# Half of the query tiles of an attention block transposed by VectorE and by transfers over DRAM

## The chip, the cores and the metric

The kernel runs on one core of a Trainium2 chip. The metric is the device time of one execution in microseconds (us), smaller is better. The core has five engines that run side by side, each in the order of its own instructions: PE (TensorE, matrix products), DVE (VectorE), ACT (ScalarE), POOL (GpSimd) and SP (SyncE, which here only issues DMA transfers). They meet through semaphores. SBUF is the working memory with 128 partitions, PSUM takes what PE writes, DRAM holds inputs, outputs and scratch tensors.

## The reference

The input is 16 images of 512 channels and 32 x 32 = 1024 positions. What is computed for each image:

```python
h = group_norm(x, 32 groups) * norm_w + norm_b
qkv = einsum('nchw,oc->nohw', h, qkv_w) + qkv_b
q, k, v = split(qkv, 3, axis=1)              # each 8 heads x 64 x 1024
attn = softmax(einsum('nhds,nhdt->nhst', q, k) * 64 ** -0.5, axis=-1)
out = einsum('nhst,nhdt->nhds', attn, v)
out = einsum('nchw,oc->nohw', out, proj_w) + proj_b
return out + x
```

The work of the attention is per image and head: scores of 1024 queries against 1024 keys, an exponential, and the product of the probabilities P (1024 x 1024) with V.

## The kernel before, in words

**Precision.** PE multiplies in a 32-bit format that keeps fewer bits than fp32 (fp32r). So factors are split into a rounded part hi and the rest lo, and a product is made of two or three passes: h, w and a (the normed input, the weights, the attention's result) have hi and lo, K has hi and lo, V has hi and lo side by side in its 128 columns, and P has hi and lo (`pt_hi`, `pt_lo`).

**Tiles and slots.** Two heads are a pair P; there are 4 pairs an image and 64 in all. A pair has 16 query tiles of 128 queries (8 a head). Every engine walks the same list of slots: slot i of pair P is query tile i, and 64 slots (q = 0 to 63) make an image. `over_images` runs the first and the last image as straight code and those between in a loop. In slot i PE does, in this order:
- the scores of tile i+2 (`scores`, L570: 4 matmuls of 128x512 into half of `ps_s`), after waiting for the exponential of tile i;
- the transposes of tile i (`transpose_p`, L557: 8 matmuls against the identity, 128x128 each, `prob` into `ps_t`), since the product with V needs keys on the partitions;
- in an even slot the product with V of the two tiles before (`pv_group`, L587: 8 key tiles x hi and lo, 16 matmuls of 128x256 into `ps_o`), and in some of them two transposes of V;
- in an odd slot a "fill" (`three_passes`, L503: 12 matmuls of 128x512 into `ps_f`), a chunk of the QKV projection of a later pair or of the output projection of the image before. All 32 odd slots of an image have one.

The other engines serve this. DVE: `max_tile` (L802) takes the negated maximum of each query of tile i+2 from `ps_s`; `pt_lo_tile` (L808) forms P lo of tile i = `ps_t` - `pt_hi` in two halves; `o_add` (L822) in odd slots adds the two halves of the last product into `U`; then what is due of `v_lo`, the residual (`proj_out`), the statistics. ACT: `exp_tile` (L682) makes `prob` of tile i+1; `pt_hi_tile` (L691) rounds the transposed tile i into `pt_hi`, two halves; `o_copy` (L715, L717) in odd slots; `qkv32` (L703) empties the fill bank `ps_f` in the slot after the fill, and PE waits for that before its next fill (`take_fill_bank`). POOL splits K and Q into hi and lo (`split_kq`, L1036 and L1042: four instructions), divides U by the sums of the softmax (`divide_pair`, L1050), and forms a lo and h lo (L1055, L1023). SP issues the DMAs in slot order: weights (`load_w`, L333), copies of K and Q to the other half of the partitions (`copy_k`, `move_q`), the reciprocals over DRAM (`spread_r`, L352 to L355, with a wait for the write between), and the residual in and out.

**Which slot does what** is set by the tables at the top (`QKV_SLOTS`, `VT_SLOTS`, `PROJ_SLOTS`, ...). There is no scheduler; each engine's order is the order of its `body`. `prob`, `ps_s`, `pt_hi` and `pt_lo` have two buffers, `ps_t` and each of the halves of `ps_o` one.

## Time and profile before

| | us |
|---|---|
| three runs | 4383.85, 4382.60, 4383.14 |
| median of the runs | 4383.14 |
| profiled execution, span from first to last instruction | 4379.0 |
| PE busy with matmuls | 4322.7 (99%) |
| PE weight loads (PEld) | 3818.0 (87%) |
| DVE busy | 3138.6 (72%) |
| ACT busy | 2902.3 (66%) |
| POOL busy | 1658.9 (38%) |
| DMA, mean busy share of the 16 engines on the kernel's queue | 29.8% for 396.59 MB |
| granted TensorE clock over the span | 1.000 |

The span is that of one profiled execution. The timed runs lie 3.6 to 4.9 us above it; that is what lies around the span. "Busy" of PE is the time in which at least one matmul is in flight. Idle time of an engine is put down to what released it. The slices of the span are alike from the second on: the kernel is in one steady pattern for 64 pairs.

### The profile page before, as it was taken

What the parts mean: (1) busy time and instruction counts of PE and PEld (TensorE: products, weight loads), DVE (VectorE), ACT (ScalarE), POOL (GpSimd) and SP (SyncE); (2) the same over time, 40 slices, a digit from 0 to 9 for tenths busy, and PEclk for the clock granted to TensorE, in tenths of its full rate; (3) what the DMA queues carried; (4) which work ended last, traced back from release to release, by engine and by line L of the source; (5) the groups of instructions that cost most, each with busy time, mean ns of one, the idle gap of its engine ahead of it and who ended that gap; (6) DMA issues with size and microseconds to landing.
All of it is one profiled execution on the core that took longest, in us unless ns stands there. A gap on an engine that the chain in (4) does not pass through costs nothing.

```text
span 4379.0 us, 81526 instructions
## 1 busy us (share of the span) xinstructions
PE 4322.7 (99%) x27264; PEld 3818.0 (87%) x27264; DVE 3138.6 (72%) x4544; ACT 2902.3 (66%) x5393; POOL 1658.9 (38%) x1226
## 2 busy tenths in 40 slices
PE   7999999999999999999999999999999999999999
PEld 6888888888888888888888888888888888888888
DVE  7777777677776767767777676777777767677666
ACT  5676666666666666666666666666666666666665
POOL 2343433334333333433344333443334333343331
PEclk9999999999999999999999999999999999999999
DMA  6213232332323223232232332323323232232223
GB/s 201 82 51 92 88 104 83 90 92 83 107 78 93 88 85 104 78 102 85 87 95 87 93 92 83 97 85 93 96 80 100 85 102 80 87 98 87 73 83 102
DMA packets 168207, 402.28 MB, mean 92 GB/s; under 512 B 21969, under 2 KB 31441, under 8 KB 167761
## 3 DMA queue, kind: packets, MB, share of 16 engines
q1 hardware_dynamic: 167760, 396.59, 29.8%
q8 instruction: 249, 4.08, 0.4%
q14 instruction: 198, 1.61, 0.1%
HBM read 253.37 MB, written 42.47 MB: 68 GB/s over the span
## 4 chain that ended last, share of the span: by engine, by line
PE 95%; DVE 3%; issue 1%; ACT 0%; DMA 0%; POOL 0%; DVEq 0%; SPq 0%; POOLq 0%
PE ps_f L503 30%; PE ps_o L587 22%; PE ps_s L570 21%; PE ps_t L557 20%; PE ps_o L547 1%; DVE pt_lo L808 1%; DVE nmax L802 0%; DVE gn_a L888 0%; DVE gn_c L890 0%; DVE gvar L886 0%; PE ps_s L653 0%; DVE gvar L884 0%; PE ps_s L503 0%; PE ps_o L594 0%; DMA R<-x 0%
## 5 line engine op out<-in xcount | busy, mean ns | idle before, releaser
L802 DVE TENSOR_REDUCE nmax<-ps_s 128x1 f32<-128x1024 f32 x1024 | 1253.1, 1224 | 1156.9 <-PE ps_s L570 1120.0
L691 ACT CAST pt_hi<-ps_t 128x512 fp32r<-128x512 f32 x2048 | 1103.6, 590 | 1307.1 <-PE ps_t L557 1305.9
L808 DVE TENSOR_TENSOR pt_lo<-ps_t,pt_hi 128x512 fp32r<-128x512 f32 x2048 | 1310.0, 681 | 8.3 <-ACT pt_hi L691 4.6
L682 ACT ACTIVATE prob<-ps_s,nmax 128x1024 f32<-128x1024 f32 x1024 | 1152.4, 1125 | 90.6 <-DVE nmax L802 60.6
L570 PE MATMUL ps_s<-K,Q 128*128 128x512 f32 x4096 | 1140.1, 400 | 7.2 <-issue 5.3
L557 PEld LDWEIGHTS ps_t<-ident,prob 128*128 128x128 f32 x8192 | 952.7, 140 | 169.4 <-DVE pt_lo L808 37.2
L557 PE MATMUL ps_t<-ident,prob 128*128 128x128 f32 x8192 | 1068.6, 273 | 16.6 <-DVE pt_lo L808 15.1
L587 PE MATMUL ps_o<-pt_hi,V 128*128 128x256 f32 x4096 | 1044.3, 293 | 3.2 <-DVE U L822 2.1
L503 PE MATMUL ps_f<-h_hi,w_ring 128*128 128x512 f32 x3024 | 1034.1, 403 | 0.8 <-issue 0.8
L587 PE MATMUL ps_o<-pt_lo,V 128*128 128x256 f32 x4096 | 1002.0, 283 | 0.0
L570 PEld LDWEIGHTS ps_s<-K,Q 128*128 128x128 f32 x4096 | 730.8, 189 | 137.1 <-issue 10.7
L587 PEld LDWEIGHTS ps_o<-pt_hi,V 128*128 128x128 f32 x4096 | 781.9, 191 | 5.6 <-issue 2.3
L587 PEld LDWEIGHTS ps_o<-pt_lo,V 128*128 128x128 f32 x4096 | 783.9, 191 | 0.0
L503 PEld LDWEIGHTS ps_f<-h_hi,w_ring 128*128 128x128 f32 x3024 | 568.3, 188 | 111.6 <-issue 1.0
L503 PE MATMUL ps_f<-h_lo,w_ring 128*128 128x512 f32 x1512 | 589.8, 390 | 0.0
L1036 POOL TENSOR_TENSOR Q<-kq,one 64x512 fp32r<-64x512 f32 x256 | 267.2, 1044 | 693.1 <-ACT kq L703 683.3
L1036 POOL TENSOR_TENSOR K<-kq,one 64x512 fp32r<-64x512 f32 x252 | 263.4, 1045 | 488.1 <-ACT kq L703 480.8
L1055 POOL TENSOR_TENSOR a_lo<-U,a_hi 128x1024 fp32r<-128x1024 f32 x64 | 152.8, 2387 | 637.1 <-ACT a_hi L722 634.8
L1050 POOL TENSOR_TENSOR U<-U,R 128x1024 f32<-128x1024 f32 x64 | 153.2, 2393 | 516.4 <-DMA R<-r_scr 512.9
L1042 POOL TENSOR_TENSOR kq<-kq,Q 64x512 f32<-64x512 f32 x256 | 335.0, 1308 | 17.5
L1042 POOL TENSOR_TENSOR K<-kq,K 64x512 fp32r<-64x512 f32 x252 | 326.8, 1297 | 17.2
L503 PEld LDWEIGHTS ps_f<-h_lo,w_ring 128*128 128x128 f32 x1512 | 285.6, 189 | 49.6
(96 smaller groups left out, 2853.4 us busy)
## 6 DMA issues: line engine op xcount, KB each, us to landing
w_ring<-w_scr SPq DMA_DIRECT2D x251, 512.0 KB, 3.6
K<-K SPq DMA_DIRECT2D x256, 256.0 KB, 3.7
x_t<-x SPq DMA_DIRECT2D x64, 512.0 KB, 4.5
Q<-kq SPq DMA_DIRECT2D x256, 128.0 KB, 2.3
R<-r_scr SPq DMA_DIRECT2D x128, 256.0 KB, 3.8
res<-x SPq DMA_DIRECT2D x120, 256.0 KB, 3.3
out<-res SPq DMA_DIRECT2D x120, 256.0 KB, 2.0
U<-x SPq DMA_DIRECT2D x16, 512.0 KB, 5.3
```

Of the source, the lines that this page charges most:

```text
L503: last = nc.tensor.matmul(bank, w(wh, k), mov[:, k, cols], start=(j == 0), stop=(j == len(steps) - 1))
L557: last = nc.tensor.transpose(ps_t[:, cols], prob[:, i % 2, cols], ident[:])
L570: last = nc.tensor.matmul(ps_s[:, i % 2, half * HALF:(half + 1) * HALF], Q[:, par, hd, t * P128:(t + 1) * P128], K[:, par, hd, hl, half * ...
L587: last = nc.tensor.matmul(ps_o[:, 0:GW], V[:, par, t, g // 4, :], pt[:, g % 2, t, :], start=(t == 0 and j == 0), stop=(t == ST - 1 and j = ...
L682: nc.scalar.activation(prob[:, i % 2, :], ps_s[:, i % 2, :], ACT.Exp, bias=nmax[:, i % 2:i % 2 + 1], accum_out=rsum[:, par, i:i + 1]).then ...
L691: nc.scalar.copy(pt_half(pt_hi, i, half), ps_t_half(half)).then_inc(pt_hi_done, 1)
L802: nc.vector.tensor_reduce(nmax[:, i % 2:i % 2 + 1], ps_s[:, i % 2, :], AX, ALU.max, negate=True).then_inc(max_done, 1)
L808: nc.vector.tensor_tensor(pt_half(pt_lo, i, half), ps_t_half(half), as32(pt_half(pt_hi, i, half)), ALU.subtract).then_inc(pt_lo_done, 1)
L1036: ins = nc.gpsimd.tensor_tensor(hi[hd], kq32[rows[hd], half, :], one[rows[hd], :].broadcast_to((D, HALF)), ALU.mult)
L1042: ins = nc.gpsimd.tensor_tensor(lo, kq32[rows[hd], half, :], hi[hd].bitcast(fp32), ALU.subtract)
L1050: nc.gpsimd.tensor_tensor(U[:, p, :], U[:, p, :], R[:], ALU.mult).then_inc(mul_done, 1)
L1055: nc.gpsimd.tensor_tensor(a_lo[:, p, :], U[:, p, :], a_hi[:, p, :].bitcast(fp32), ALU.subtract).then_inc(a_lo_done, 1)
```

## The change

Of every four query tiles the first two (i % 4 = 0, 1; "array tiles") are handled as before. The last two (i % 4 = 2, 3; `by_moves`; "moved tiles") no longer go through PE's transposes. For them

- `scores` reads the keys in another order (`by_quads`: runs of 32 columns), so that blocks come to lie where they are wanted;
- `turn_tile`: DVE transposes `prob` in place, in 32x32 blocks (one instruction of 128x1024);
- `write_turned`: SP writes the turned tile, 512 KB, to the DRAM tensor `p_scr` (128 partitions x 4 runs of 1 KB);
- `read_turned`: SP reads two tiles back in four DMAs, each onto 32 partitions (32 x 4 runs of 2 KB, 256 KB), into `pt_lo`;
- `moved_hi`: ACT rounds `pt_lo` into `pt_hi`, `moved_lo`: DVE subtracts, `pt_lo` = `pt_lo` - `pt_hi`, each in two halves of 128x1024 with both operands in SBUF.

The product of a moved group (two tiles) comes later: at the start of its fourth slot after, that is in slots 8, 12, and 0 and 4 of the next pair (`product_at`). So products are made in the order 5 and 7 of the pair before, then 0, 1, 2, ... The moved group always uses buffer 1 of `pt_hi` and `pt_lo`, the array groups buffer 0. New waits: ACT's exponential of an array tile waits until the write of the moved tile that used the same buffer of `prob` has landed (`p_out`); the reads wait for the product that freed the buffer; PE, in a product of a moved group, waits ahead of the last key tile for the next group's second write to have landed. `copy_k` and `move_q` are issued two slots later (4 after the fill instead of 2), the last image-quarter's QKV slots begin at 49 instead of 45, and some other slots move.

What moves on DVE. Two slots of the loop's body, slots 22 and 23 (tiles 6 and 7 of the second pair); `pt_lo` twice is P lo, `U` the sum of a product, `V` the lo part of V. Before:

```order
L802 TENSOR_REDUCE nmax<-ps_s 128x1
L807 ISA
L808 TENSOR_TENSOR pt_lo<-ps_t,pt_hi 128x4x128
L807 REGISTER_ALU
L808 TENSOR_TENSOR pt_lo<-ps_t,pt_hi 128x4x128
L801 REGISTER_ALU
L802 TENSOR_REDUCE nmax<-ps_s 128x1
L807 ISA
L808 TENSOR_TENSOR pt_lo<-ps_t,pt_hi 128x4x128
L807 REGISTER_ALU
L808 TENSOR_TENSOR pt_lo<-ps_t,pt_hi 128x4x128
...
L822 TENSOR_TENSOR U<-ps_o,o_tmp 64x256
```

The same two slots of the changed kernel (with its own line numbers):

```order
L922 STREAM_TRANSPOSE prob<-prob 128x1024
L909 REGISTER_ALU
L910 TENSOR_REDUCE nmax<-ps_s 128x1
L922 STREAM_TRANSPOSE prob<-prob 128x1024
L909 REGISTER_ALU
L910 TENSOR_REDUCE nmax<-ps_s 128x1
L928 TENSOR_TENSOR pt_lo<-pt_lo,pt_hi 128x8x128 x2
L1099 REGISTER_ALU
L946 TENSOR_TENSOR U<-ps_o,o_tmp 64x256
```

The four subtractions of two tiles are gone; a block transpose stands ahead of each maximum, and the two larger subtractions of the group before stand in the second slot, between its maximum and the sum of the product.

What moves on ACT, in a moved tile's even slot that follows a QKV fill. In the row names `prob` is the exponential, `kq` the emptied fill bank. Before:

```order
L682 ACTIVATE prob,rsum<-ps_s,nmax 128x1024
L688 ISA
L691 CAST pt_hi<-ps_t 128x4x128
L688 REGISTER_ALU
L691 CAST pt_hi<-ps_t 128x4x128
L698 REGISTER_ALU
L703 ACTIVATE kq<-ps_f,b_qkv 128x512
```

Now:

```order
L774 ACTIVATE prob,rsum<-ps_s,nmax 128x1024
L791 CAST pt_hi<-pt_lo 128x8x128 x2
L798 ISA
L800 REGISTER_ALU
L803 ACTIVATE kq<-ps_f,b_qkv 128x512
```

The rounding of P hi now reads what the DMA has brought into `pt_lo`, and the emptying of the fill bank stands behind it.

What moves on SP, around the slots 2 to 4 of a pair, where `spread_r` has its place. Before:

```order
L339 DMA K<-K 64x2x512
L340 DMA K<-K 64x2x512
L352 DMA r_scr<-rT 16x128
L353 REGISTER_ALU
L354 DMA R<-r_scr 64x1024
L355 DMA R<-r_scr 64x1024
L296 REGISTER_ALU
L333 DMA w_ring<-w_scr 128x1024
```

Now:

```order
L414 DMA p_scr<-prob 128x4x256
L405 DMA r_scr<-rT 16x128
L406 REGISTER_ALU
L407 DMA R<-r_scr 64x1024
L408 DMA R<-r_scr 64x1024
L413 REGISTER_ALU
L414 DMA p_scr<-prob 128x4x256
L390 REGISTER_ALU
L392 DMA K<-K 64x2x512
L393 DMA K<-K 64x2x512
L349 REGISTER_ALU
L386 DMA w_ring<-w_scr 128x1024
```

The write of tile 3 stands behind the whole of `spread_r` with its wait. The diff, cut to its core:

```diff
-QKV_SLOTS = [b + 2 * c for b in (1, 13, 29, 45) for c in range(CHUNKS)]
+QKV_SLOTS = [b + 2 * c for b in (1, 13, 29, 49) for c in range(CHUNKS)]
...
+def by_moves(i):
+    return i % 4 >= 2
...
+def product_at(s):
+    if s % 4 == 2:
+        return 0, s // 4 * 2
+    return (-1, 5 + s // 2) if s < 8 else (0, s // 2 - 3)
...
+            def write_turned(P, i):
+                k = i // 4
+                sp.wait_ge(turned, P * TURNED + 2 * k + i % 2 + 1)
+                sp.dma_start(p_scr[k, :, :, i % 2, :].rearrange("j p f -> p j f"),
+                             prob[:, i % 2, :].rearrange("p (j f) -> p j f", j=QUADS)).then_inc(p_out[i % 2], 16)
+
+            def read_turned(k, pv):
+                if pv is None:
+                    sp.wait_ge(p_out[1], 16)
+                else:
+                    sp.wait_ge(pv_done, pv)
+                for j in range(QUADS):
+                    sp.dma_start(pt_lo[j * SQ:(j + 1) * SQ, 1].rearrange("p t s -> p (t s)")
+                                 .rearrange("p (a f) -> p a f", a=QUADS).bitcast(fp32),
+                                 p_scr[k, j].rearrange("(a p) x f -> p a (x f)", p=SQ)).then_inc(pt_in[j], 16)
...
                 for q in range(PAIRS * TILES):
                     p, i = q // TILES, q % TILES
                     P = n * PAIRS + p
+                    if by_moves(i):
+                        write_turned(P, i)
...
-                    if (j := qkv_at(q - 2, has_next)) is not None:
+                    if (j := qkv_at(q - 4, has_next)) is not None:
...
+                    if i % 4 == 0 and i > 0:
+                        read_turned(i // 4 - 1, None if at_first(P) and i == 4 else product_count(P, i))
+                    if i == 0 and (p > 0 or has_prev):
+                        read_turned(3, product_count(P, 0))
...
+                        keys = K[:, par, hd, hl, half * HALF:(half + 1) * HALF]
+                        if by_moves(i):
+                            keys = by_quads(K[:, par, hd, hl, :], half)
...
                 for t in range(ST):
+                    if g % 2 == 1 and t % (ST // 2) == 0:
+                        pe.wait_ge(moved_lo_done, 2 * moved_group(P, 2 * g) + 1 + t // (ST // 2))
+                    if g % 2 == 1 and t == ST - 1 and not (isinstance(count, int) and count == PAIRS * N_IMG * GRP):
+                        pe.wait_ge(p_out[1], 16 * moved_group(P, 2 * g) + 32)
...
-                    transpose_p(P, i)
+                    if not by_moves(i):
+                        transpose_p(P, i)
+                    if i % 2 == 0:
+                        back, g = product_at(i)
+                        if back == 0 or p > 0 or has_prev:
+                            pv_group(P + back, (p + back) % 2, g, product_count(P, i))
...
+                if not by_moves(i) and not (at_first(P) and i < 2):
+                    act.wait_ge(p_out[i % 2], 16 * moved_group(P, i))
...
+            def moved_hi(P, k, pv):
+                for j in range(QUADS):
+                    act.wait_ge(pt_in[j], 16 * (P * TURNED // 2 + k + 1))
+                if pv is not None:
+                    act.wait_ge(pv_done, pv)
+                for half in range(2):
+                    nc.scalar.copy(moved_half(pt_hi, half), moved_half(pt_lo, half).bitcast(fp32)).then_inc(moved_hi_done, 1)
...
-                    pt_hi_tile(P, i)
+                    if not by_moves(i):
+                        pt_hi_tile(P, i)
+                    elif i % 2 == 0 and i > 2:
+                        moved_hi(P, i // 4 - 1, None if at_first(P) and i == 6 else product_count(P, i - 2))
...
+            def turn_tile(P, i):
+                dve.wait_ge(exp_done, P * TILES + i + 1)
+                nc.vector.transpose(prob[:, i % 2, :], prob[:, i % 2, :]).then_inc(turned, 1)
+
+            def moved_lo(P, k):
+                for half in range(2):
+                    dve.wait_ge(moved_hi_done, 2 * (P * TURNED // 2 + k) + half + 1)
+                    nc.vector.tensor_tensor(moved_half(pt_lo, half), as32(moved_half(pt_lo, half)),
+                                            as32(moved_half(pt_hi, half)), ALU.subtract).then_inc(moved_lo_done, 1)
...
+                    if by_moves(i):
+                        turn_tile(P, i)
                     if i + 2 < TILES:
                         max_tile(P, i + 2)
...
-                    pt_lo_tile(P, i)
+                    if not by_moves(i):
+                        pt_lo_tile(P, i)
+                    if i % 4 == 3 and i > 3:
+                        moved_lo(P, i // 4 - 1)
+                    elif i == 3 and (p > 0 or has_prev):
+                        moved_lo(P - 1, 3)
...
-                    if i == 4 and (p > 0 or has_prev):
-                        divide_pair(P - 1, (p - 1) % PAIRS)
+                    if i == 5 and (p > 0 or has_prev):
+                        divide_pair(P - 1, (p - 1) % PAIRS, product_count(P, 4))
```

`product_count(P, s)` is the number of products made up to the one of slot s, `array_tiles` and `moved_group` count array tiles and moved groups ahead of one, `moved_half` picks half of the key tiles of a moved group.

## Rows read from the trace of the kernel before

**Rows 1.** The page: busy time of the engines, and the chain that ended last

```profile
PE 4322.7 (99%) x27264; PEld 3818.0 (87%) x27264; DVE 3138.6 (72%) x4544; ACT 2902.3 (66%) x5393; POOL 1658.9 (38%) x1226
...
PE 95%; DVE 3%; issue 1%; ACT 0%; DMA 0%; POOL 0%; DVEq 0%; SPq 0%; POOLq 0%
```

**Rows 2.** Groups by line and shape: busy us, mean ns of one | idle before, releaser

```profile
L808 DVE TENSOR_TENSOR pt_lo<-ps_t,pt_hi 128x512 fp32r<-128x512 f32 x2048 | 1310.0, 681 | 8.3 <-ACT pt_hi L691 4.6
L802 DVE TENSOR_REDUCE nmax<-ps_s 128x1 f32<-128x1024 f32 x1024 | 1253.1, 1224 | 1156.9 <-PE ps_s L570 1120.0 <-issue 33.8
L682 ACT ACTIVATE prob<-ps_s,nmax 128x1024 f32<-128x1024 f32 x1024 | 1152.4, 1125 | 90.6 <-DVE nmax L802 60.6 <-issue 24.0
...
L691 ACT CAST pt_hi<-ps_t 128x512 fp32r<-128x512 f32 x2048 | 1103.6, 590 | 1307.1 <-PE ps_t L557 1305.9
...
L822 DVE TENSOR_TENSOR U<-ps_o,o_tmp 64x256 f32<-64x256 f32 x512 | 215.3, 420 | 12.0 <-ACT o_tmp L717 2.8
...
L703 ACT ACTIVATE kq<-ps_f,b_qkv 128x512 f32<-128x512 f32 x252 | 177.4, 704 | 0.0
...
L722 ACT CAST a_hi<-U 128x1024 fp32r<-128x1024 f32 x64 | 67.6, 1056 | 9.8 <-POOL U L1050 9.4
...
L894 DVE TENSOR_SCALAR U<-U,gn_a,gn_c 128x1024 f32<-128x1024 f32 x16 | 12.8, 797 | 0.0
...
L913 DVE TENSOR_TENSOR h_lo<-x_t,h_hi 128x1024 fp32r<-128x1024 f32 x2 | 2.4, 1222 | 0.4 <-ACT h_hi L728 0.4
```

**Rows 3.** Timeline of two slots: start us, duration us, engine line op

```profile
2200.01 0.76 PEld L570 LDWEIGHTS ps_s<-K,Q 128*128 128x128 f32 x4 [0.97 <-issue]
...
2200.81 1.03 PEld L557 LDWEIGHTS ps_t<-ident,prob 128*128 128x128 f32 x8
...
2201.81 0.19 PEld L587 LDWEIGHTS ps_o<-pt_hi,V 128*128 128x128 f32 x1
...
2203.84 0.77 PEld L570 LDWEIGHTS ps_s<-K,Q 128*128 128x128 f32 x4
...
2205.64 0.19 PEld L503 LDWEIGHTS ps_f<-h_hi,w_ring 128*128 128x128 f32 x1
...
2208.29 0.87 PEld L570 LDWEIGHTS ps_s<-K,Q 128*128 128x128 f32 x4
```

**Rows 4.** Timeline of the first image, POOL, and DVE with two SBUF operands

```profile
68.05 2.49 POOL L1036 TENSOR_TENSOR K<-kq,one 64x512 fp32r<-64x512 f32 x2 [3.07 <-ACT kq L703]
...
68.46 1.18 DVE L907 SCALAR_TENSOR_TENSOR a_hi<-U,a_hi 128x512 fp32r<-128x512 f32 x1 [0.24 <-ACT a_hi L737]
...
76.73 0.69 DVE L907 SCALAR_TENSOR_TENSOR a_hi<-U,a_hi 128x512 fp32r<-128x512 f32 x1 [0.23 <-ACT a_hi L737]
```

**Rows 5.** DMA issues: out<-in, count, KB each, median us to landing

```profile
K<-K SPq DMA_DIRECT2D x256, 256.0 KB, 3.7
...
Q<-kq SPq DMA_DIRECT2D x256, 128.0 KB, 2.3
R<-r_scr SPq DMA_DIRECT2D x128, 256.0 KB, 3.8
...
out<-res SPq DMA_DIRECT2D x120, 256.0 KB, 2.0
...
w_scr<-a_hi SPq DMA_DIRECT2D x8, 512.0 KB, 4.2
...
r_scr<-rT SPq DMA_DIRECT2D x64, 8.0 KB, 3.2
```

**Rows 6.** Windows: PE, PEld, DVE, ACT, POOL busy, granted clock, DMA share, GB/s

```profile
30.00:32.00 2.00, 2.00 (x11) 1.65 (x10) 1.59 (x3) 0.69 (x1) 0.00 (x0) 1.00 1.03 422
...
2405.00:2406.00 1.00, 1.00 (x11) 1.00 (x10) 0.97 (x2) 1.00 (x3) 0.00 (x0) 1.00 0.94 219
```

**Rows 7.** SP: timeline of one copy of K, and its wait in `spread_r`

```profile
2140.51 0.59 SPq L339 DMA_DIRECT2D K<-K  x1
...
SPq L354 <- DMA r_scr<-rT: 128.3, 64, 4.0
```

More of the change, by code:

```diff
@@ L58, with array_tiles, moved_group, product_count @@
 NORM_SLOTS = [31, 33, 35, 41]
-H_SLOTS = [40, 41, 42, 43]
-X_SLOTS = {12: 2, 37: 3}
-A_HI_SLOTS = [0, 1, 2, 8]
+H_SLOTS = [40, 42, 44, 46]
+X_SLOTS = {13: 2, 39: 3}
+A_HI_SLOTS = [0, 3, 8, 9]
 A_HI_SLOTS_LAST = [53, 55, 57]
 PREP_SLOTS = [1, 3, 5, 7, 9, 11, 13, 15]
+SQ = 32
+QUADS = P128 // SQ
+TURNED = TILES // 2
+def by_moves(i):
+    return i % 4 >= 2
+def array_tiles(P, i):
+    return P * ST + i // 4 * 2 + min(i % 4, 2)
+def moved_group(P, s):
+    return P * TURNED // 2 + s // 4
+def product_at(s):
+    if s % 4 == 2:
+        return 0, s // 4 * 2
+    return (-1, 5 + s // 2) if s < 8 else (0, s // 2 - 3)
+def product_count(P, s):
+    return 1 if isinstance(P, int) and P == 0 and s == 2 else P * GRP + s // 2 - 1
 def found(slots, q):
@@ L195, in build @@
         pt_lo_done = sem("pt_lo_done")
+        turned = sem("turned")
         v_lo_done = sem("v_lo_done")
@@ L223, in build @@
         x_in = [sem(f"x_in{i}") for i in range(KT)]
+        p_out = [sem(f"p_out{i}") for i in range(2)]
+        pt_in = [sem(f"pt_in{i}") for i in range(QUADS)]
         r_out = sem("r_out")
@@ L233, in build, with at_first @@
         last_use = BLOCKS * N_IMG - KT - 3
+        def at_first(P):
+            return isinstance(P, int) and P == 0
         def over_images(eng, body):
@@ L251, in pt_half, with by_quads, moved, moved_half @@
             return pt[:, i // 2 % 2, half * ST // 2:(half + 1) * ST // 2, (i % 2) * P128:(i % 2 + 1) * P128]
+        def by_quads(keys, half):
+            return keys.rearrange("p (t j s) -> p j t s", j=QUADS, s=SQ)[:, half * QUADS // 2:(half + 1) * QUADS // 2]
+        def moved(pt, blocks):
+            return pt[:, 1].rearrange("p t s -> p (t s)").rearrange("p (q t s) -> p q t s", q=2 * QUADS, s=SQ)[:, :, blocks, :]
+        def moved_half(pt, half):
+            return moved(pt, slice(half * ST // 2, (half + 1) * ST // 2)).rearrange("p q t s -> p q (t s)")
         def first_bank(c):
@@ L552, in transpose_p @@
                 for half in range(2):
-                    if i > 0 or not (isinstance(P, int) and P == 0):
-                        pe.wait_ge(pt_lo_done, 2 * (P * TILES + i) - 1 + half)
+                    if i > 0 or not at_first(P):
+                        pe.wait_ge(pt_lo_done, 2 * array_tiles(P, i) - 1 + half)
                     for t in range(half * ST // 2, (half + 1) * ST // 2):
@@ L969, in body @@
                         dve.wait_ge(v_hi_done, (n * PAIRS + j[0]) * PIECES + j[1] + 1)
+                    if i % 2 == 1:
+                        if has_next and p == PAIRS - 1 and i == 3:
+                            dve.wait_ge(h_lo_done, KT * (n + 2))
+                        back, g = product_at(i - 1)
+                        if back == 0 or p > 0 or has_prev:
+                            o_add(P + back, (p + back) % PAIRS, g, product_count(P, i - 1))
                     if i == 1 and (p > 0 or has_prev):
-                        o_add(P - 1, (p - 1) % PAIRS, GRP - 1)
                         if not has_prev and p == 1:
```

80 lines of the change are left out of this document (44 added, 36 removed).

## The prediction

> **What bounds the kernel now.** I read the page's busy times first, then the chain that ended last: PE is busy 99% of the span and makes 95% of the chain, DVE 3%, DMA 0% [rows 1]. The groups by line come next: DVE's and ACT's large idle sums (1156.9 us before L802, 1305.9 before L691) are waits for PE, not waits of PE [rows 2]. So the span is the sum of PE's instructions, 4379.0 / 256 = 17.1 us for four slots, and any time taken out of PE counts until another engine or a round trip is late. The timeline of two slots gives the parts [rows 3], by starts of weight loads: scores 0.80 us (2200.01 to 2200.81), transposes 1.00 (to 2201.81), product with its small tail 2.03 (to 2203.84), and an odd slot with its fill 4.45 (2203.84 to 2208.29).
>
> **What goes from PE.** 8 of 16 tiles of 64 pairs lose their transposes: 512 x 1.00 = 512 us. The same slots keep the rest. The reordered reads of K and P are runs of 32 columns; no row shows such a read by PE. Lower bound nothing (as many columns as now); upper bound a scores block that takes twice its 0.80 us, 512 x 0.80 = 410 us. I take nothing, since the count of columns is the same, and leave the upper end to the range. PE's floor for the span is then 4379 - 512 = 3867 us, or 15.1 us for four slots.
>
> **What comes to DVE.** Gone are 1024 of 2048 subtractions, half of the busy 1310.0 us, 655. New are 512 subtractions of 128x1024 with both operands in SBUF; L913 is that operation, 1.222 us [rows 2], together 626. New are 512 block transposes of 128x1024; the trace has none. Bounds: 0.80 (L894, one operand in SBUF, the fastest pass over this shape) and 2.45 (two passes at L802's 1.224). I take 1.22, one pass, as L802 and L913 both need: 625. DVE goes from 3138.6 to 3735 us. For this price alone the Trainium skill has a number, in "VectorE: DVE Perf Modes", The three transpose paths: 311 ns for 128x128 in bf16; an estimate from it, with 896 more columns at that page's clock, is 1.24 us, which would change the sum by 10 us; no run here shows it.
>
> **A price that the busy times hide: a shared port.** L907 is a DVE instruction of 512 columns with two SBUF operands. Alone it takes 0.69 us; beside POOL's L1036 it takes 1.18, and POOL's pair 2.49 [rows 4]. So 0.49 us more for 512 columns, and 1.0 more for each of the new 1024-column subtractions while POOL works. The old subtractions read one operand from PSUM and have kept their mean of 0.68 beside POOL all the time. ACT empties the fill of slot A1 (names below) at about 12 us of the period, POOL's split (two of about 1.2 and two of about 1.3 us, two engines of half height after one another) runs from 12.8 to about 17.9, and the new subtractions begin at 13.6. K and Q chunks fall in such a slot in 8 of an image's 16 periods. There the two subtractions take 4.4 us, not 2.45.
>
> **The period laid out.** Call the four slots A0, A1 (array tiles), M2, M3 (moved). PE starts them at 0, 3.9, 8.5 and 11.4, and the next A0 at 15.1. Hand-overs are about 0.2 (brackets in [rows 4]). Four returns must be in time.
>
> (1) The sum of the product. DVE in M2: turn 8.5 to 9.7, maximum to 10.9. In M3: turn to 12.1; the maximum needs the scores (11.4 + 0.8 + 0.2), to 13.6; the two subtractions to 16.05, `o_add` (0.42 [rows 2]) to 16.5. PE's next product needs it at 15.1 + 1.8 = 16.9. In time by 0.4. Beside POOL it is 18.4 and a hand-over: PE waits 1.6 us, in 128 periods: 205 us.
>
> (2) The read. SP issues four DMAs when PE has ended the product of A0, 3.9. An issue takes 0.59 [rows 7], so the last goes out 1.8 later and lands 3.7 to 3.8 after that, as K and R pieces of 256 KB do [rows 5]: 5.6. By bandwidth 1 MB takes 2.5 us at the 422 GB/s of large writes to DRAM and 4.8 at the 219 of the copies of K [rows 6]; with the 2.0 us of a small landing that is 4.5 to 6.8. ACT then needs two roundings of 1.056 (L722) and 0.704 for `qkv32` (L703) [rows 2], behind which PE's fill in M3 waits, due at 12.2. So the read may take 12.2 - 2.1 - 0.7 - 0.1 - 3.9 = 5.4. I take 5.7: a wait of 0.3, in the other 128 periods (in the first it goes into the 1.6): 38 us.
>
> (3) The write. Turned at 9.7, landed after about 3.3 (256 KB take 2.0, 512 KB behind others 4.2 [rows 5]), 13.0; the exponential of A0 waits for it, 1.125 [rows 2] and a hand-over to 14.4; due 15.1. In time by 0.7, nothing added; at a landing of 4.2 it would be 0.2 late.
>
> (4) `spread_r`. In slot 2 SP writes the reciprocals behind 512 KB, waits (2.0 us in the mean, up to 4.0 [rows 7]; landing 3.2 [rows 5]), issues two reads of 256 KB, and only then the write of tile 3. That goes out at about 15.2 instead of 12.5 and lands at about 19.2; the exponential of tile 5 waits for it until 20.5, when PE wanted it at 19.0. 1.5, less what (1) or (2) gave already, 1.2: 64 x 1.2 = 77 us. PE's own wait ahead of its last key tile (18.6) hides in the same stall.
>
> Queued behind those waits: on ACT the exponential and `qkv32`, on SP all DMAs of later slots. One of these counts: Q's first half is moved in slots 13 and 61, behind the 1 MB read of the slot before, and wanted one slot later. It lands some 6 us after the read starts (5.6, and Q's 128 KB), against 4.5 of the slot: 1.5 x 31 = 46 us. What else is done once an image in these slots (statistics, a hi, h hi, each about a microsecond, mostly covered) I put at 1 us an image, 15.
>
> DMA as a whole is no bound: 396.59 MB take 29.8%; 537 MB more at that rate add 40% of 4379 us, 80% of the new span at worst, less at the rates of [rows 6]. ACT loses 1024 x 0.590 and gains 512 x 1.056: nothing.
>
> **Sum.** 3867 + 205 + 38 + 77 + 46 + 15 = 4248 us for the span. The median of the runs shown lies 4.1 above the profiled span, so 4252.
>
> **The rivals.**
> - *All covered.* POOL's split and DVE's subtraction miss each other and reads come back in under 5.4 us: what is left is PE's floor and some 30 us, 3900. For it: every return but (1) is within 1 us of its due time. Against: (1) has POOL's start tied to the very ACT instruction that precedes DVE's turn.
> - *The read is slow, and the kernel slower than before.* Four DMAs onto 32 partitions each, the place is (2). K's copies, onto 64 partitions, run at 219 GB/s where the stores from 128 reach 422 [rows 6], but they also read SBUF. If the rate is 219 and the landing 2.0 behind it, the read takes 6.8 + issue overlap, 7.0; the wait is 1.6 in every period: 128 x 1.3 more, 4252 + 166 = 4418. Slower than before from a read of about 6.8.
>  By the Trainium skill, "SBUF — State Buffer", Door 1: The DMA port swizzle, a transfer to 32 partitions reaches only 8 of 16 ports, 189 GB/s at 1 MiB; an estimate by it is 5.5 us and a landing, 7.5, and 4500 us. K's 219 GB/s agrees with it; a read from DRAM to 32 partitions is in no row.
> - *The block transpose takes two passes*, 2.45 us. DVE then needs 3735 + 630 + 250 (shared port) = 4615 us, is the bound, and with a few per cent of waits the time is 4700. Slower from about 1.5 us a transpose, since every 0.1 adds 51 us to an engine that is full. For it: the data are 32-bit and go through a reshaping stage; against: nothing in the rows.
> - *In between*: some of (1) to (4) absorb one another, 4100; or the write lands at 4.2 and the read at 6.2, 4340 to 4380, about no change.
> - That the change doesn't do what it says is excluded: the order of the instructions shows the transposes gone and the others in place.
>
> **Chances.** The forecast's case (4130 to 4330) 0.42; all covered 0.10; between that and the forecast 0.10; 4330 to 4374 0.09; within 0.2% of before (4374 to 4392, about what a measurement can tell from no change) 0.05; slow read 0.13; two passes or another engine-wide cost, PE's strided read among them, 0.11. So faster 0.71, same 0.05, slower 0.24. The range leaves out half of "all covered" below and most of the two-pass case above: 3980 to 4460.
>
> **What would show it.** In the profile after: no PE row for half of the transposes and a span less PE's idle of about 3870; `prob<-prob` at 1.2 us; the subtraction with two SBUF operands in two forms, 1.2 and about 2.2, the longer beside POOL; idle of PE ahead of the products released by DVE's `U`, about 200 us; idle ahead of the fill released by ACT's `kq` under 100; ACT's exponential released by the write's landing once a pair; DMA share 55 to 75%. The prediction is wrong if DVE's transposes are far from 1.2, if the reads' landing is over 6.5 or under 4.5 after SP's first issue, or if the subtraction shows one duration only.

## The result, and the profile after

| | before | after |
|---|---|---|
| median of the runs, us | 4382.87 | 4665.47 (4655.47 to 4671.41) |
| ratio | | 1.0643, 95% interval 1.0628 to 1.0658 |
| span of the profiled execution, us | 4379.0 | 4653.7 |
| granted TensorE clock over the span | 1.000 | 0.964 |

The changed kernel is slower by 283 us; the forecast was 4252. The page of the changed kernel: busy times, queue (packets, MB, share), chain, and the groups that answer to [rows 1, 2, 5].

```profile
PE 4139.7 (89%) x23168; PEld 3492.5 (75%) x23168; DVE 3794.4 (82%) x4544; ACT 2872.7 (62%) x4881; POOL 1844.3 (40%) x1226
...
q1 hardware_dynamic: 585552, 933.56, 72.2%
...
PE 42%; DMA 22%; DVE 14%; issue 10%; ACT 6%; SPq 5%; ACTq 0%; DVEq 0%; POOL 0%; POOLq 0%
...
L774 ACT ACTIVATE prob<-ps_s,nmax 128x1024 f32<-128x1024 f32 x1024 | 1145.7, 1119 | 711.3 <-DMA p_scr<-prob 553.4
...
L928 DVE TENSOR_TENSOR pt_lo<-pt_lo,pt_hi 128x1024 fp32r<-128x1024 f32 x512 | 767.7, 1539 | 12.2 <-ACT pt_hi L791 11.9
...
L922 DVE STREAM_TRANSPOSE prob<-prob 128x1024 f32<-128x1024 f32 x512 | 628.2, 1227 | 2.5
...
p_scr<-prob SPq DMA_DIRECT2D x512, 512.0 KB, 3.7
pt_lo<-p_scr SPq DMA_DIRECT2D x1024, 256.0 KB, 4.7
```

The chain was 95% PE before [rows 1] and is 42% PE now; DMA, DVE, ACT and SP have most of the rest. The block transpose costs what one pass costs. No engine is full, so the time is in waits. The waits of the changed kernel (who, for what: us in total, times, longest):

```profile
ACT pt_hi L791 <- DMA pt_lo<-p_scr: 651.9, 250, 6.9
ACT prob L774 <- DMA p_scr<-prob: 553.4, 302, 5.4
...
PE ps_f L581 <- ACT kq L803: 125.4, 104, 4.0
...
PE ps_s L651 <- DMA Q<-kq: 108.5, 32, 5.8
...
PE ps_f L581 <- ACT v L803: 89.4, 63, 2.7
...
PE ps_o L674 <- DVE V L934: 45.3, 47, 3.0
...
PE ps_s L651 <- ACT prob L774: 39.5, 51, 3.8
PE ps_o L674 <- DVE U L946: 38.3, 25, 3.5
...
SPq L407 <- DMA r_scr<-rT: 236.8, 64, 10.2
```

Before, ACT waited for PE [rows 2]. Now it waits for the landing of reads in 250 of 256 periods, 2.6 us each, and in 302 cases for that of a write, 1.8 each. The last row is the wait inside `spread_r`: 236.8 us in 64 against 128.3 [rows 7], with the write of tile 3 behind it.

Two stretches of the changed kernel's timeline follow (start, duration; the brackets hold idle before and releaser). In the first, one read of a moved group and Q's move behind it:

```profile
2317.36 1.19 PE L651 MATMUL ps_s<-K,Q 128*128 128x512 f32 x4
...
2317.42 1.75 SPq L424 DMA_DIRECT2D pt_lo<-p_scr  x4
...
2319.28 0.49 SPq L399 DMA_DIRECT2D Q<-kq  x1
...
2324.28 2.00 ACT L791 CAST pt_hi<-pt_lo 128x1024 fp32r<-128x1024 f32 x2 [2.29 <-DMA pt_lo<-p_scr]
2324.80 1.20 PE L651 MATMUL ps_s<-K,Q 128*128 128x512 f32 x4 [2.63 <-DMA Q<-kq]
```

The product of A0 ends where the next scores start (2317.36), the reads go out at once, and the rounding starts 6.9 after the first of them. PE's scores wait 2.63 for Q, whose DMA (2319.28, and a second behind it) stands behind the reads. For the read this is the common case: over the 256 reads of the trace the median from the first issue to the landing of the fourth piece is 6.9 us and to the rounding 7.0, and only 15 reads go out more than 0.1 us after the product's end. The second stretch is one of these 15; it has the wait for the fill bank and the write of tile 3:

```profile
2336.26 1.19 PE L651 MATMUL ps_s<-K,Q 128*128 128x512 f32 x4
...
2336.70 0.33 SPq L386 DMA_DIRECT2D w_ring<-w_scr  x1
...
2337.56 1.75 SPq L424 DMA_DIRECT2D pt_lo<-p_scr  x4
...
2345.47 1.99 ACT L791 CAST pt_hi<-pt_lo 128x1024 fp32r<-128x1024 f32 x2 [4.59 <-DMA pt_lo<-p_scr]
...
2347.37 0.68 ACT L803 ACTIVATE kq<-ps_f,b_qkv 128x512 f32<-128x512 f32 x1
2347.60 0.47 SPq L407 DMA_DIRECT2D R<-r_scr  x1
...
2348.10 0.79 PE L581 MATMUL ps_f<-h_hi,w_ring 128*128 128x512 f32 x1 [2.95 <-ACT kq L803]
...
2348.82 0.52 SPq L414 DMA_DIRECT2D p_scr<-prob  x1
...
2353.51 1.11 ACT L774 ACTIVATE prob<-ps_s,nmax 128x1024 f32<-128x1024 f32 x1 [3.03 <-DMA p_scr<-prob]
```

PE ends the product of A0 where the next scores start, at 2336.26; that is 3.9 in the forecast's period. The first read goes out 1.3 later, behind a load of weights, and the rounding starts 7.9 after it. ACT has the fill bank's emptying behind its two roundings, so PE's fill starts after 2.95 of idle. The write of tile 3 goes out at 2348.82, behind `spread_r`, and the exponential waits for it until 2353.51. Windows of the same stretch (PE, PEld, DVE, ACT, POOL busy, clock, DMA share, GB/s):

```profile
2338.00:2340.00 2.00, 2.00 (x12) 1.75 (x12) 2.00 (x3) 1.87 (x4) 0.60 (x1) 1.00 0.94 300
...
2342.00:2344.00 2.00, 2.00 (x18) 1.96 (x17) 1.95 (x3) 0.00 (x0) 0.00 (x0) 1.00 1.06 226
...
2346.00:2348.00 2.00, 0.00 (x0) 0.00 (x0) 1.87 (x3) 2.00 (x4) 0.00 (x0) 0.84 0.04 12
2348.00:2350.00 2.00, 1.90 (x5) 1.51 (x6) 1.25 (x2) 1.98 (x5) 1.82 (x2) 0.50 0.52 137
...
2352.00:2354.00 2.00, 2.00 (x6) 1.52 (x6) 0.00 (x0) 0.49 (x1) 1.78 (x3) 0.50 0.32 111
```

Two things stand here that the mean of 72.2% hides. The queue is full (0.94 and 1.06 in the windows from 2338 and 2342) in the first 6 us in which the read is under way, with a weight load beside it, and empty (0.04) when everybody waits for its consequences. And the clock falls within PE's 2.95 of idle (0.84 in the window from 2346) and is at 0.50 of full, the 1.2 GHz level, in the windows from 2348 and 2352: a wait of 3 us is followed by a fill at half speed.

### The profile page after: what moved, and what is told of

Its sections match the earlier page's. It is cut to its first block, busy times and chain, and to the rows that moved or that the text cites. A ratio compares the mean times of both kernels' runs of the same rounds, so it can differ in the third digit from the quotient of the medians.

```text
span 4653.7 us, 74053 instructions
## 1 busy us (share of the span) xinstructions
PE 4139.7 (89%) x23168; PEld 3492.5 (75%) x23168; DVE 3794.4 (82%) x4544; ACT 2872.7 (62%) x4881; POOL 1844.3 (40%) x1226
## 3 DMA queue, kind: packets, MB, share of 16 engines
q1 hardware_dynamic: 585552, 933.56, 72.2%
## 4 chain that ended last, share of the span: by engine, by line
PE 42%; DMA 22%; DVE 14%; issue 10%; ACT 6%; SPq 5%; ACTq 0%; DVEq 0%; POOL 0%; POOLq 0%
PE ps_f L581 14%; PE ps_o L674 13%; DMA pt_lo<-p_scr 11%; PE ps_s L651 10%; PE ps_t L635 5%; DVE pt_lo L928 4%; DMA Q<-kq 4%; DMA p_scr<-prob 4%; SPq L424 4%; DVE nmax L910 3%; ACT pt_hi L791 2%; DMA r_scr<-rT 2%; DVE prob L922 2%; DVE U L946 1%; ACT kq L803 1%
## 5 line engine op out<-in xcount | busy, mean ns | idle before, releaser
L774 ACT ACTIVATE prob<-ps_s,nmax 128x1024 f32<-128x1024 f32 x1024 | 1145.7, 1119 | 711.3 <-DMA p_scr<-prob 553.4
L651 PE MATMUL ps_s<-K,Q 128*128 128x512 f32 x4096 | 1192.8, 414 | 151.1 <-DMA Q<-kq 108.5
L581 PE MATMUL ps_f<-h_hi,w_ring 128*128 128x512 f32 x3024 | 1069.6, 415 | 214.9 <-ACT kq L803 125.4
L791 ACT CAST pt_hi<-pt_lo 128x1024 fp32r<-128x1024 f32 x512 | 510.9, 1045 | 665.0 <-DMA pt_lo<-p_scr 651.9
L916 DVE TENSOR_TENSOR pt_lo<-ps_t,pt_hi 128x512 fp32r<-128x512 f32 x1024 | 657.0, 682 | 149.8 <-ACT pt_hi L782 148.5
L928 DVE TENSOR_TENSOR pt_lo<-pt_lo,pt_hi 128x1024 fp32r<-128x1024 f32 x512 | 767.7, 1539 | 12.2 <-ACT pt_hi L791 11.9
L782 ACT CAST pt_hi<-ps_t 128x512 fp32r<-128x512 f32 x1024 | 553.5, 592 | 290.4 <-PE ps_t L635 284.2
L922 DVE STREAM_TRANSPOSE prob<-prob 128x1024 f32<-128x1024 f32 x512 | 628.2, 1227 | 2.5
L635 PEld LDWEIGHTS ps_t<-ident,prob 128*128 128x128 f32 x4096 | 483.5, 143 | 103.3 <-DVE pt_lo L916 35.8
L635 PE MATMUL ps_t<-ident,prob 128*128 128x128 f32 x4096 | 554.1, 278 | 2.4 <-DVE pt_lo L916 2.0
L1169 POOL TENSOR_TENSOR Q<-kq,one 64x512 fp32r<-64x512 f32 x256 | 330.8, 1292 | 454.9 <-ACT kq L803 440.1
L1175 POOL TENSOR_TENSOR kq<-kq,Q 64x512 f32<-64x512 f32 x256 | 381.8, 1491 | 17.5
```

Of the source, the lines that this page charges most:

```text
L581: last = nc.tensor.matmul(bank, w(wh, k), mov[:, k, cols], start=(j == 0), stop=(j == len(steps) - 1))
L635: last = nc.tensor.transpose(ps_t[:, cols], prob[:, i % 2, cols], ident[:])
L651: last = nc.tensor.matmul(ps_s[:, i % 2, half * HALF:(half + 1) * HALF], Q[:, par, hd, t * P128:(t + 1) * P128], keys, start=(hl == 0), st ...
L774: nc.scalar.activation(prob[:, i % 2, :], ps_s[:, i % 2, :], ACT.Exp, bias=nmax[:, i % 2:i % 2 + 1], accum_out=rsum[:, par, i:i + 1]).then ...
L782: nc.scalar.copy(pt_half(pt_hi, i, half), ps_t_half(half)).then_inc(pt_hi_done, 1)
L791: nc.scalar.copy(moved_half(pt_hi, half), moved_half(pt_lo, half).bitcast(fp32)).then_inc(moved_hi_done, 1)
```

## The experiments

All times are medians; the diffs are shortened to what each run changes; the base is the changed kernel, 4665, unless another is named.

### The floor and the two halves of the cost

**e5, PE's part alone.** The moved tiles' transposes are left out, and with them all that took their place: the product of a moved group reads constants.

```diff
 def write_turned / read_turned / moved_hi / turn_tile / moved_lo
+                pass
-    pe.wait_ge(moved_lo_done, ...)
-    act.wait_ge(p_out[i % 2], ...)
```

> Only what the change takes away: the changed kernel without the block transposes, the writes and reads, the roundings and subtractions of the moved groups and every wait on them (the products of moved groups multiply constant tiles). The working of the forecast has PE's floor at 3867 us of span, 3871. If it is right, this runs at 3860 to 3930 at the full clock. Rival: PE pays for the reordered keys and P (runs of 32 columns), up to 410 us more, or falls to the low clock without any DMA; then 4000 or more.

Measured 3934.36 (ratio 0.8974), clock 0.999, 4 us above the range expected and well under the rival's 4000. The forecast's 3867 was 68 us short for the span. The page of e5:

```profile
PE 3877.7 (99%) x23168; PEld 3405.7 (87%) x23168; DVE 2519.9 (64%) x3522; ACT 2400.3 (61%) x4369; POOL 1653.4 (42%) x1226
```

Weight loads of one period in its timeline:

```profile
2003.60 0.88 PEld L639 LDWEIGHTS ps_s<-K,Q 128*128 128x128 f32 x4
2004.53 1.04 PEld L623 LDWEIGHTS ps_t<-ident,prob 128*128 128x128 f32 x8
...
2009.51 0.19 PEld L569 LDWEIGHTS ps_f<-h_hi,w_ring 128*128 128x128 f32 x1
...
2012.16 0.87 PEld L639 LDWEIGHTS ps_s<-K,Q 128*128 128x128 f32 x4
...
2016.12 0.19 PEld L569 LDWEIGHTS ps_f<-h_hi,w_ring 128*128 128x128 f32 x1
...
2018.84 0.88 PEld L639 LDWEIGHTS ps_s<-K,Q 128*128 128x128 f32 x4
```

The scores with K read in runs of 32 columns are those made in A0 and A1, such as the block at 2003.60. It has 0.88 of weight loads against 0.87 in [rows 3] (2208.29 there), and the next work follows 0.93 after its start, against 0.91 for the block at 2012.16, which reads K in order. So this read costs next to nothing. The period is 15.24 (2003.60 to 2018.84) against the forecast's 15.1; 0.14 x 256 = 36 us of the 68. Where the time is can be seen in the fill: 2.65 behind transposes (2009.51 to 2012.16), as before the change, and 2.72 behind scores (2016.12 to 2018.84). The product likewise takes 1.93 behind transposes and 2.03 behind scores. What takes the transposes' place behind the scores costs about 0.1 more, so a tile's transposes gave back 445 / 512 = 0.87 us and not 1.00.

**e6, no transfers.** Writes, reads and the waits for them are left out; transposes, roundings and subtractions stay and work on what lies there. **e9** is e6 with POOL's split held until the subtraction is over.

```diff
 def write_turned / read_turned:
+                pass
-    act.wait_ge(p_out[i % 2], ...);  act.wait_ge(pt_in[j], ...)
+    if i % 4 == 2: pool.wait_ge(moved_lo_done, ...)      # e9 only, ahead of split_kq
```

> The changed kernel without the writes and reads over DRAM and without every wait on them; VectorE's block transposes, ACT's roundings and VectorE's subtractions stay. By my forecast's terms this costs the floor, the shared port's 205 us and about 15: 4090. If the transfers are what went wrong, the time is between 4000 and 4130, and over 500 of the 798 us between 3867 and 4665 are theirs. Rival: VectorE, now over 80% busy, cannot keep its returns in time even without transfers; 4250 to 4350.

> The kernel without transfers (4267 us, 333 above PE's part alone), with POOL's splits kept off VectorE's subtraction of moved groups. My forecast had 205 us for the shared port, measured where DVE is the late engine it should be at its largest here. Theory C1: 150 to 220 us gained, 4050 to 4115. Rival: the port is a smaller part, and the rest is VectorE's queue as such (a block transpose ahead of each maximum, and the sum of the product and the lo part of V, for which PE's product waits, behind the two subtractions): 30 to 100 gained, 4170 to 4235.

Measured 4266.66 (e6) and 4088.47 (e9). So e6's theory failed and its rival held: without any transfer the returns of VectorE are already late. e9 came out as its theory said. Group of the subtraction on DVE (busy, mean ns) in e6:

```profile
L910 DVE TENSOR_TENSOR pt_lo<-pt_lo,pt_hi 128x1024 fp32r<-128x1024 f32 x512 | 773.2, 1550 | 0.3 <-ACT pt_hi L773 0.3
```

The same group in e9:

```profile
L910 DVE TENSOR_TENSOR pt_lo<-pt_lo,pt_hi 128x1024 fp32r<-128x1024 f32 x512 | 668.8, 1346 | 0.3 <-ACT pt_hi L773 0.3
```

Holding POOL back shortens the subtraction by 204 ns in the mean, 104 us in all, and the kernel by 178. So the shared port is real and of the size forecast (205) where nothing else is late. The vector work costs 332 over e5 in all, 154 without that collision. What PE waits for in e6:

```profile
PE ps_o L660 <- DVE V L916: 138.4, 99, 2.5
PE ps_o L660 <- DVE U L928: 91.8, 55, 3.7
```

One such wait in its timeline:

```profile
2224.66 4.01 DVE L910 TENSOR_TENSOR pt_lo<-pt_lo,pt_hi 128x1024 fp32r<-128x1024 f32 x2
...
2228.60 0.41 DVE L928 TENSOR_TENSOR U<-ps_o,o_tmp 64x256 f32<-64x256 f32 x1
2228.93 0.40 DVE L916 TENSOR_TENSOR V<-ps_o,V 128x256 fp32r<-128x256 f32 x1
...
2229.39 0.39 PE L660 MATMUL ps_o<-pt_hi,V 128*128 128x256 f32 x1 [1.38 <-DVE V L916]
```

In half of the periods DVE takes the lo part of V from `ps_o` behind the sum `U`, and the product waits for that too. It is the larger of the two waits, and the forecast's step (1) had only `U`. With POOL held back (e9) the two are 52.8 and 45.0.

**e10, no vector work.** The block transpose and the subtraction are left out; transfers and ACT's roundings stay. **e14** is e10 with a quarter of the read's bytes, **e15** with a quarter of the write's, **e16** with the orders of e12 (below).

```diff
 def turn_tile / moved_lo:
+                pass
-    p_scr[k, j].rearrange(...)         # e14: 32 partitions x 2 KB, one run of four
+    p_scr[k, j, 0:SQ]
-    prob[:, i % 2, :]                  # e15: one of four runs
+    prob[:, i % 2, 0:256]
```

> The changed kernel without VectorE's block transposes and its subtractions of the moved groups: the writes wait for the exponential, PE's product for ACT's rounding. Transfers, ACT's roundings and all their waits stay. If the two halves of the loss add up (333 us without transfers, 398 for the transfers), this takes 3934 + 398 = 4330. Rival: the transfers alone are hidden when VectorE gives their writes free earlier, and the loss comes from the two in one chain; 4000 to 4150.

> The transfers alone (e10: no block transposes, no subtraction on the moved tiles; 4493 us) with a quarter of the bytes of every read; the rest of the moved tiles holds old values. Theory (the time of the read's bytes is most of the 559 us that the transfers cost by themselves over e5): 4200 or less. Rival (the cost is the order in which SyncE and ScalarE take their work, whatever the bytes): 4420 or more.

> e10 with a quarter of the bytes of every write instead. Theory (the write is the smaller part, and what it frees is partly taken by the read behind it): 4350 to 4450. Rival (the write's bytes count as much as the read's): under 4300.

> e10 with the two orders of e12 (ScalarE's copy ahead of moved_hi; Q moved ahead of the read, r read after the write of tile 3), all bytes moved. Theory (more than half of the transfers' 559 us is other work queued behind a wait on ScalarE and SyncE): about 4200, at most 4300. Rival (it is the bytes): 4400 or more.

Measured: e10 4493.29, e14 4046.51, e15 4430.54, e16 4162.77. e10 missed both its theory (4330) and its rival; e14, e15 and e16 came out as their theories said. The transfers alone cost 559 over e5. Fewer bytes in the read give back 447 of it, fewer in the write 63, and the two orders with every byte moved 331. These overlap: a late read costs much when other work is queued behind it, and less when it is not. ACT's wait for the read in e16, against 650.3 us in e10:

```profile
ACT pt_hi L795 <- DMA pt_lo<-p_scr: 511.7, 246, 6.7
```

ACT still waits 512 us for the read, and yet the kernel is only 228 over the floor, since PE's fill no longer stands behind that wait (in e10 PE waits 211 us for the fill bank, in e16 for nothing of it).

### The transfers in the whole kernel

**e1**: the same 1 MB is read by four DMAs of 128 partitions x 2 KB. **e2**: a quarter of the read's bytes. **e7**: a quarter of the write's.

```diff
-    sp.dma_start(pt_lo[j * SQ:(j + 1) * SQ, 1]..., p_scr[k, j].rearrange("(a p) x f -> p a (x f)", p=SQ))
+    sp.dma_start(pt_lo[:, 1]...[:, j * 512:(j + 1) * 512], p_scr[k, j].rearrange("p x f -> p (x f)"))   # e1
```

> The changed kernel, but each of the four reads of a moved group brings 2 KB onto all 128 partitions instead of four runs of 2 KB onto 32 (same bytes, same size of piece, same number of DMAs; the keys land in the wrong places). In the trace of the changed kernel a read took 7.8 us from the first issue to the rounding that waits for it, at a DMA share near 1.0 and 226 to 300 GB/s. Theory A, the span of 32 partitions holds the rate down: the read takes about 5.5 us, the wait before the rounding falls from 652 us to under 200 and the time from 4665 to about 4430. Theory B, it is the volume or the number of pieces: the read takes as long as before and the time stays within 20 us of 4665.

> The changed kernel, but each of the four reads brings one run of 2 KB onto each of its 32 partitions instead of four, a quarter of the bytes (the rest of the tile is constant). Theory A and theory B (rate or volume of the read) both expect the read at about 3.5 to 4 us and a time of about 4350, with the wait before the rounding gone; a rival, that issue and fixed latency of four DMAs and not their data make the read late, expects 6 us or more and at least 4600.

> The changed kernel, but each write of a turned tile carries one of its four runs of 1 KB a partition, 128 KB instead of 512 (the rest of the scratch tensor is filled once at the start). ACT waits 553 us for these writes in the changed kernel. If the write's landing gates the exponential and so PE, or its bytes delay the reads, 150 to 250 us less, 4415 to 4515, and ACT's wait under 200. Rival: the wait for the write hides in the wait for the read; under 50 us less.

Measured: e1 4573.93 (92 less), e2 4407.60 (258 less), e7 4610.15 (55 less). e1 lies between its two theories, with 468.3 us of waits for the read instead of under 200. e2 excludes its rival: the bytes matter, not issue and latency alone. e7 is near its rival: ACT's wait for the write fell from 553.4 to 231.5, and little of that reached the time. The DMA row of the read in e1:

```profile
pt_lo<-p_scr SPq DMA_DIRECT2D x1024, 256.0 KB, 3.9
```

The landing falls from 4.7 to 3.9 by the partitions alone (in e2, with a quarter of the bytes, it is 1.9), and the queue's share from 72.2 to 64.9% for the same bytes. This is the direction of the rule in the Trainium skill, "SBUF — State Buffer", Door 1: The DMA port swizzle: a transfer to 32 partitions reaches half of the ports. By e1 it is worth 92 us here, not the bulk. In e2 the wait for the read is gone, but ACT's wait for the write rises from 553.4 to 1091.0: the next return in line has taken the read's place, and the time is 58 us above the 4350 expected.

### The orders

**e3**: POOL's split held until the subtraction is over (as e9). **e4**: SP issues the move of Q one slot earlier, ahead of the read, and reads the reciprocals back after the write of tile 3. **e8**: both.

```diff
+    if i == 3: read_r(P - 1, ...)                      # e4; spread_r keeps the write alone
-    if (j := qkv_at(q - 4, has_next)) ... move_q(...)
+    if (j := qkv_at(q - 3, has_next)) ... move_q(...)
```

> The changed kernel, but POOL begins the split of a chunk made in the second slot of four only when VectorE has ended the subtraction of the moved group that follows, so that the two no longer run side by side. In the changed kernel that subtraction has a mean of 1.54 us, 1.2 at best. Theory C, the shared port costs what I had forecast, or a good part of it: mean 1.22 us and 80 to 200 us less, 4465 to 4585. Rival: with the reads late, the longer subtraction is hidden behind other waits; mean 1.22 and the time within 30 us of 4665.

> The changed kernel with two things reordered on SP: Q is moved one slot earlier, ahead of the read of that slot, and the reads of the reciprocals stand behind the write of tile 3 instead of ahead of it. The changed kernel waits 108 us for Q and, once a pair, about 3 us before the exponential of tile 5. Theory D, these two are a real part of the loss: Q's wait gone and 64 waits of about 2 us gone, 4665 - 108 - 130 and some of the low clock, about 4400. Rival: the transfers only trade places, and the reads of P or of the reciprocals become late instead, less than 60 us gained.

> The two reorderings together: Q's move and the reciprocals' reads as in the run with SP's order changed (4558 us), and POOL's splits kept off VectorE's subtraction (4607 us). If the two losses are separate, 4665 - 107 - 58 = 4500. If they cover one another, no better than 4550. Faster than the kernel before (4383) I expect of neither.

Measured: e3 4606.99 (58 less), e4 4557.96 (108 less), e8 4612.06 (53 less, worse than e4). All three missed their main theories: e3 lies between theory and rival (the subtraction's mean fell to 1.32, not 1.22), e4 was expected at 4400, e8 is the case in which the two edits don't add. e4 has two edits in one, and no run parts them. The port's 178 is worth 58 where PE waits for transfers anyway. In e8 the two edits meet: POOL's later split is what the earlier move of Q reads, and SP waits for it with all its DMAs behind. Wait row of e8 (196.7 us in e4):

```profile
SPq L399 <- POOL kq L1179: 286.8, 98, 5.8
```

**e11**: ACT empties the fill bank ahead of `moved_hi`, not behind it. **e12**: e11 and e4. **e13**: e12, and POOL's split of K (not of Q; the expectation calls it that of the hidden states) held until the subtraction is over.

```diff
-    moved_hi(...)            # ahead of o_copy and qkv32
     qkv32(...)
+    moved_hi(...)
```

> The changed kernel with ACT's emptying of the fill bank put ahead of the rounding of the moved group in the same slot, so that PE's next fill no longer stands behind the read. PE waits 171 + 117 us (weight loads ahead of the fills) for it in the changed kernel, and part of the low clock follows such waits. Theory A2: this queueing is how the slow read reaches PE; 4665 - 150 to 250, 4415 to 4515. Rival: the exponential of the next slot stands behind the rounding as well, and PE waits for that instead; under 70 us gained.

> The order on ACT of the run before this one and the order on SP of the earlier run (4558 us) together. If both act on different stalls: 4558 less what the ACT order gains by itself, 4350 to 4450, perhaps the first version not slower than the kernel before. If they hide one another: 4520 or more.

> e12 (ScalarE copies the K projection out ahead of moved_hi, the move of Q is issued ahead of the read, r is read after the write of tile 3), and in the K chunks GpSimd's splitting of the hidden states is held until the subtraction on the moved tiles is over. Theory (the shared port costs time wherever both engines work, and it can be had back in the best order too): 4369 less 30 to 100 us, 4270 to 4340. Rival (GpSimd's split comes late then, and TensorE's next fill waits for it): 4369 or slower, up to 4450.

Measured: e11 4635.08 (30 less), e12 4368.91 (297 less; ratio to before 0.9967, interval 0.9957 to 0.9976), e13 4298.50 (367 less; ratio 0.9807, interval 0.9790 to 0.9823). Waits of e12:

```profile
ACT pt_hi L795 <- DMA pt_lo<-p_scr: 486.5, 239, 6.9
...
ACT prob L778 <- DMA p_scr<-prob: 426.6, 287, 5.8
...
PE ps_o L678 <- DVE U L950: 83.5, 37, 3.7
```

The last of them in e13:

```profile
PE ps_o L678 <- DVE U L950: 51.4, 45, 3.4
```

Alone, e4 and e11 give 108 and 30; together 297. e11 was what its rival said, e12 and e13 lie in the ranges of their theories. Each alone moves the wait: e4 ends PE's wait for Q (108.5 to nothing), and PE then waits 201.4 for `kq` instead of 125.4, whose instruction is still behind the read on ACT; e11 ends the wait for `kq`, and the exponential behind the writes takes it over (704.7 on ACT instead of 553.4; PE's scores wait 123.7 for it instead of 39.5, and still 104.7 for Q). In e12 PE waits for neither `kq` nor, but once, Q. e13 beats the kernel before clear of noise, by 1.9%. Its gain fell in the range expected, but its reason as expected is not borne out: the mean of the subtraction did not fall (1498 ns in e12, 1514 in e13). The split of K no longer meets it (45 subtractions in e12, none in e13), but POOL's division of U now does (none, 31); Q's split meets it as often in both. Of the 70 us less of span, 34 are less idle of PE, 32 of them the wait for `U`; the other 36 are PE's matmuls being shorter in flight, with a granted clock of 0.987 instead of 0.979. Why `U` comes earlier is open.

## Why the prediction was wrong

Against e5 the changed kernel has 718 us more span: 4139.7 - 3877.7 = 262 in which the same 23168 matmuls are longer busy, and the other 456 as idle time of PE (514.0 against 57.7). The forecast had 381 for all of that. Of its own signs of being wrong one came true: the read had landed 6.9 after SP's first issue, and the limit was 6.5. Other signs missed too: PE waited 214.8 us for the fill bank (`kq` 125.4, `v` 89.4) and not under 100, its products 38.3 for `U` and not about 200, and ACT's exponential waited for a write 302 times and not once in each of 64 pairs. By the forecast's steps:

- **PE's floor** (3867): 3935. The transposes went, 445 us of busy time instead of 512, since the work that takes their place behind the scores costs about 0.1 more each time. The upper end kept for the strided read of K was not needed.
- **DVE's prices**: right. Transpose 1.227 (1.22 taken), subtraction 1.218 in the median, DVE busy 3794 (3735, the difference being the port). The two-pass rival is excluded.
- **(1) the shared port** (205): right in size, 178 between e6 and e9; 58 in the whole kernel, where it is covered by other waits. In e6 219 of the 512 subtractions run beside a split of K or Q and take 0.77 more in the mean, against 256 and 1.0 in the forecast. Left out was V's lo part, 0.42 behind `o_add` in 128 periods: with it the return is at 16.5 + 0.4 + 0.2 = 17.1 against a due time of 16.9, late even without POOL. In e6 PE waits more for it (138.4) than for `U` (91.8). So the size came out near 205 partly by luck.
- **(2) the read** (38): the step that failed, with (3). The forecast had the landing 5.7 after the first issue and PE's fill 0.3 late behind it, in 128 periods. It landed 6.9 after the first issue (median of 256), ACT waited 2.6 for it in each of 250 periods, and PE's wait for the fill bank was 214.8 us in 167 times. Issuing was faster than forecast: the fourth DMA went out 1.3 after the first, not 1.8. The term that was mis-sized is the landing of that fourth one, 5.5 after its issue and not 3.7 to 3.8. K's and R's landings [rows 5], from which that was taken, had been measured in a queue that was 29.8% busy, and it is 72.2% now; K's own landing rose from 3.7 to 6.0 with it, while R's stayed at 3.9. That the bytes count is shown by e14 and e2. Over all four pieces the median is 4.7 and the longest 8.1.
- **(3) the write** (0): ACT waited 553 us for it. A slack of 0.7 us, worked out from a landing of 3.3, was no ground for a zero: the median landing was 3.7, and whatever was late in (1) or (2) came on top. Its own bytes are a small part (e7: 55 us). Its place in SP's order is likely the larger: in e4 ACT's wait for it is 254.9, but e4 moves Q as well.
- **(4) `spread_r` and Q** (77 + 46): the mechanisms are in the trace, and PE's wait for Q was 108.5 us instead of 46, 3.4 in each of 32 instead of 1.5. Undone together they gave 108 (e4), near the 123 of the sum. But this was an accident of what was late next: with ACT's order mended first (e11) the same edit gives 266.
- **Adding the steps**: vector work alone cost 332 and transfers alone 559; both, 731, so the two cover one another by 160. The shortfall is inside each: the forecast had 205 + 15 for the first and 38 + 77 + 46 = 161 for the second. It took each wait against an undisturbed schedule, with slacks of 0.3 to 0.7 us. That a stall moves every later hand-over on engines that work in order, and so uses up such a slack, fits e4, e11 and e12, but no run measures it by itself.
- **The clock**, named nowhere in the forecast. Cut into windows of 2 us, the changed kernel's trace has PE busy x (1 - clock) = 144 us in all, e5's 5. So 139 of the 262 us of longer busy time are the clock's, a fifth of the loss. In e6, where the transfers are left out, this sum is 57 (of 89 longer busy), in e12 83 (of 158). The other 123 us of the changed kernel fall at the full clock. Its busy time is broken by 365 idles of over 0.15 us, e5's by 33, and before each the last matmul counts as busy to its end, where otherwise the next would overlap it; that this is all of the 123 is not shown.

**The rivals.** The slow read had the right place, the right sign and the right length, 7.0 us; but it put 4418 to it, with the forecast's other terms, and was 250 short. Its cause, the reach of 32 partitions, is worth 92 us by e1, whose reads still take 6.4 to the rounding. "All covered" rested on every return being in time, which e5 alone shows (3934, not 3900). The order of ACT, `qkv32` behind `moved_hi`, was in the forecast as a due time; that this order could be mended more cheaply than the transfer came out only with e11, e12 and e16.

## What to carry to other kernels

When an engine's work is replaced by a round trip through DRAM, list on every in-order engine what is queued behind each new wait, and put ahead of it whatever doesn't need the data, before asking how fast the trip is: here the two orders were worth 297 us of 731, and one of them alone 30. Take a transfer's length from a row in which the queue is as full as it will be, not from the quiet kernel, and don't count slack smaller than the spread of what feeds it. A bound engine that begins to idle for microseconds at a time may also lose its clock, so a stall's price is more than its length.
